# Channel attention of a fused two-block kernel: convolutions in the order q, k, cnn, v; norms by GpSimd's power, softmax of two keys by tanh

## What was changed

TensorE convolves in the order q, k, cnn, v instead of cnn, q, k, v. The q squares are summed inside the k convolution, the k squares and dot products inside the cnn convolution; they are now summed for both keys and both rows of a head on every partition, in six narrow groups of 8 passes instead of two, and the two channel-gate groups move into and behind the v convolution. The inverse norms are computed by GpSimd (`pow` with -0.5) instead of ScalarE's ln and exp. The softmax of two keys is 0.5 + 0.5 (tanh(a/2) - tanh(b/2)), a and b the scores less the larger one. With ln and exp go two table loads of ScalarE. The swap of the shares between partitions goes too. The copy of v goes in two halves. The preparation of later weights (`later`, five matmuls and five VectorE copies) moves from ahead of the softmax's end to behind the joining, where it takes the place of three of four filler matmuls.

```diff
@@ tensor
-            convolve(CNN)
             pe.wait_ge(qkv_ready, 1)
-            convolve(Q, range(TAPS - 1))
+            convolve(Q)
+            pe.wait_ge(qkv_ready, 2)
+            convolve(K, range(TAPS - 1))
             pe.wait_ge(loaded["pack_r"], 16)
-            pe.wait_ge(cg_ready, 1)
-            narrow(TINY_BANK, 0, part("ci1"), pooled[:]).then_inc(ci1_in, 1)
-            convolve(Q, (TAPS - 1,))
-            pe.wait_ge(qkv_ready, 2)
-            convolve(K, (0,))
-            pe.wait_ge(ci_ready, 1)
-            narrow(TINY_BANK, 1, part("ci2"), ci_hidden[:]).then_inc(ci2_in, 1)
-            convolve(K, range(1, TAPS))
+            pe.wait_ge(squares_ready, 1)
+            narrow(SUMS_BANK, slice(0, 1), part("phase_sum"), sums[:, 0:1])
+            narrow(SUMS_BANK, slice(1, 2), part("phase_sum_swap"), sums[:, 0:1]).then_inc(q_sums_in, 1)
+            convolve(K, (TAPS - 1,))
+            convolve(CNN, range(TAPS - 1))
+            pe.wait_ge(squares_ready, 2)
+            pe.wait_ge(dots_ready, 2)
+            narrow(SUMS_BANK, slice(2, 3), part("phase_sum"), sums[:, 1:2])
+            narrow(SUMS_BANK, slice(3, 4), part("phase_sum_swap"), sums[:, 1:2])
+            narrow(SUMS_BANK, slice(4, 8, 2), part("phase_sum"), sums[:, 2:4])
+            narrow(SUMS_BANK, slice(5, 8, 2), part("phase_sum_swap"), sums[:, 2:4][:, ::-1]).then_inc(sums_in, 1)
+            convolve(CNN, (TAPS - 1,))
             pe.wait_ge(qkv_ready, 3)
             convolve(V, range(TAPS - 1))
-            pe.wait_ge(squares_ready, 2)
-            pe.wait_ge(dots_ready, 2)
-            narrow(SUMS_BANK, 0, part("phase_sum"), sums[:, 0:3])
-            narrow(SUMS_BANK, 3, part("phase_sum_swap"), sums[:, 2:4]).then_inc(sums_in, 1)
+            pe.wait_ge(cg_ready, 1)
+            narrow(TINY_BANK, slice(0, 1), part("ci1"), pooled[:]).then_inc(ci1_in, 1)
             convolve(V, (TAPS - 1,))
+            pe.wait_ge(ci_ready, 1)
+            narrow(TINY_BANK, slice(1, 2), part("ci2"), ci_hidden[:]).then_inc(ci2_in, 1)
             mm(bank(PC_BANK), part("pc"), cg[:], start=True, stop=True).then_inc(pc_ready, 1)
-            (the later weights' matmuls, moved behind the joining)
-            keep_warm(WARM[7], TINY_BANK)
             pe.wait_ge(mix_ready, 1)
             for c in range(2):
+                pe.wait_ge(vs_ready, c + 1)
                 mm(quarter(bank(SI1_BANKS[c]), c), w_mix[:, 0:P], quarter(vs, c), start=True, stop=True).then_inc(si_ready, 1)
...
-            keep_warm(4, SI1_BANKS[0])
+            (the later weights' matmuls)
+            keep_warm(1, SI1_BANKS[0])
@@ scalar
+            act.wait_ge(qs_ready, 1)
+            fn(junk[0][:], qs[:], ACT.Square, accum_out=sums[:, 0:1]).then_inc(squares_ready, 1)
+            act.wait_ge(ks_ready, 1)
+            fn(junk[1][:], ks[:], ACT.Square, accum_out=sums[:, 1:2]).then_inc(squares_ready, 1)
             act.wait_ge(loaded["pack_r"], 16)
-            act.wait_ge(conv0_ready, 1)
+            act.wait_ge(conv0_ready, 3)
             fn(cg[:], bank(CONV_BANK[CNN]), ACT.Gelu, bias=part("dw_b"), accum_out=pooled[:]).then_inc(cg_ready, 1)
             act.wait_ge(ci1_in, 1)
             fn(ci_hidden[:], ps[:, TINY_BANK, 0:1], ACT.Gelu, bias=part("ci_b1"), scale=1.0 / (H * W)).then_inc(ci_ready, 1)
+            act.wait_ge(below_ready, 1)
+            fn(shares[:], below[:], ACT.Tanh, scale=0.5).then_inc(shares_ready, 1)
             act.wait_ge(ci2_in, 1)
             act.wait_ge(small_ready, 2)
             fn(gate[:], ps[:, TINY_BANK, 1:2], ACT.Tanh, bias=half_ci_b2[:], scale=0.5).then_inc(gate_ready, 1)
-            (squares of q; table(LOG_EXP); squares of k; Ln and Exp of the norms)
             act.wait_ge(conv0_ready, 4)
             act.wait_ge(gated_ready, 1)
-            fn(vs[:], bank(CONV_BANK[V]), ACT.Identity, scale=gate[:]).then_inc(vs_ready, 1)
-            act.wait_ge(peak_ready, 1)
-            fn(expo[:], scores[:], ACT.Exp, bias=low[:], scale=-1.0, accum_out=total[:]).then_inc(expo_ready, 1)
-            table(GELU)
+            for c in range(2):
+                fn(quarter(vs, c), quarter(bank(CONV_BANK[V]), c), ACT.Identity, scale=gate[:]).then_inc(vs_ready, 1)
@@ vector
+            dve.wait_ge(q_sums_in, 1)
+            v.tensor_scalar(q_norm[:], ps[:, SUMS_BANK, 0:2], EPS_NORM * EPS_NORM, None, ALU.max).then_inc(q_clipped, 1)
...
             dve.wait_ge(sums_in, 1)
-            (clip, scale, scores, low; after exp: reciprocal, prob, shuffle)
+            v.tensor_scalar(k_norm[:], ps[:, SUMS_BANK, 2:4], EPS_NORM * EPS_NORM, None, ALU.max).then_inc(k_clipped, 1)
+            dve.wait_ge(rq_ready, 1)
+            link(v.scalar_tensor_tensor(out=dots[:], in0=grid(ps[:, SUMS_BANK, 4:8], 2), scalar=part("temp"), in1=by_row(q_norm),
+                                        op0=ALU.mult, op1=ALU.mult))
+            dve.wait_ge(rk_ready, 1)
+            link(v.tensor_tensor(scores[:], dots[:], by_key(k_norm), ALU.mult))
+            link(v.tensor_tensor(peak[:], scores[:, :, 0], scores[:, :, 1], ALU.max))
+            v.tensor_tensor(below[:], scores[:], by_row(peak), ALU.subtract).then_inc(below_ready, 1)
+            dve.wait_ge(shares_ready, 1)
+            link(v.tensor_tensor(lead[:], shares[:, :, 0], shares[:, :, 1], ALU.subtract))
+            link(v.tensor_scalar(prob[:], lead[:], 0.5, 0.5, ALU.mult, ALU.add))
             for n, m in enumerate(stages):
                 v.tensor_scalar(after_attention[:, m], after_attention[:, m], prob[:, 0:1], None, ALU.mult).then_inc(own_ready, 1)
                 if n == 0:
-                    dve.wait_ge(shuffled, 2)
+                    dve.wait_ge(gate_ready, 1)
+                    v.tensor_scalar(gate[:], gate[:], 0.5, 0.5, ALU.mult, ALU.add).then_inc(gated_ready, 1)
                 dve.wait_ge(own_ready, n + 1)
-                v.scalar_tensor_tensor(out=w_mix[:, m], in0=w_mix[:, m], scalar=swapped[:, 1:2], in1=after_attention[:, m],
+                v.scalar_tensor_tensor(out=w_mix[:, m], in0=w_mix[:, m], scalar=prob[:, 1:2], in1=after_attention[:, m],
                                        op0=ALU.mult, op1=ALU.add).then_inc(mix_ready, 1)
...
             (the VectorE copies of the later weights now stand behind the sums y)
@@ gpsimd
             g.tensor_tensor(wide_w, wide_w, part("in_w").unsqueeze(1).broadcast_to(list(wide_w.shape)), ALU.mult).then_inc(wc_ready, 1)
+            pool.wait_ge(q_clipped, 1)
+            g.tensor_tensor(q_norm[:], q_norm[:], root[:], ALU.pow).then_inc(rq_ready, 1)
+            pool.wait_ge(k_clipped, 1)
+            g.tensor_tensor(k_norm[:], k_norm[:], root[:], ALU.pow).then_inc(rk_ready, 1)
             pool.wait_ge(loaded["pack_c"], 16)
             g.tensor_scalar(w_og[:], part("outw"), part("nrm_g"), None, ALU.mult).then_inc(wog_ready, 1)
```

More of the change, by code:

```diff
@@ L159, in build @@
         idle = sb("idle", [P, P])
[L160 to L163, removed]
+        pooled, ci_hidden, half_ci_b2, half_si_b2, gate = (
+            sb(n, [P, 1]) for n in ("pooled", "ci_hidden", "half_ci_b2", "half_si_b2", "gate"))
+        dots, scores, below, shares = (sb(n, [P, 2, 2]) for n in ("dots", "scores", "below", "shares"))
+        peak, lead, prob, q_norm, k_norm, root = (sb(n, [P, 2]) for n in ("peak", "lead", "prob", "q_norm", "k_norm", "root"))
+        sums = sb("sums", [P, 4])
         ps = ctx.enter_context(nc.psum_tensor("ps", [P, 8, 512], F32))
@@ L250, in build @@
         (rs_ready, tn_ready, xb_ready, bias_ready, qkv_ready, conv0_ready, cg_ready,
-         squares_ready, ks_ready, qs_ready) = map(sem, [
+         squares_ready, qs_ready, ks_ready) = map(sem, [
             "rs_ready", "tn_ready", "xb_ready", "bias_ready", "qkv_ready", "conv0_ready",
[L253 to L258, removed]
+            "cg_ready", "squares_ready", "qs_ready", "ks_ready"])
+        (qswap_ready, dots_ready, vs_ready, ci1_in, ci_ready, ci2_in, gate_ready, q_sums_in, sums_in, root_ready, q_clipped, k_clipped,
+         rq_ready, rk_ready, below_ready, shares_ready) = map(sem, [
+            "qswap_ready", "dots_ready", "vs_ready", "ci1_in", "ci_ready", "ci2_in", "gate_ready", "q_sums_in", "sums_in", "root_ready",
+            "q_clipped", "k_clipped", "rq_ready", "rk_ready", "below_ready", "shares_ready"])
+        (chain, gated_ready, own_ready, mix_ready, shuffled, pc_ready, pcb_ready, si_ready, sg_ready, sp_ready, tanh_ready, cm_ready,
          cat_ready, cgl_ready) = map(sem, [
-            "chain", "gated_ready", "scaled", "own_ready", "mix_ready", "shuffled", "pc_ready", "pcb_ready", "si_ready", "sg_ready", "sp_ready",
+            "chain", "gated_ready", "own_ready", "mix_ready", "shuffled", "pc_ready", "pcb_ready", "si_ready", "sg_ready", "sp_ready",
             "tanh_ready", "cm_ready", "cat_ready", "cgl_ready"])
@@ L335, in _, with narrow @@
             keep_warm(WARM[3], CONV_BANK[CNN])
-            def narrow(b, first, weights, data):
+            def narrow(b, cols, weights, data):
```

(72 more changed lines are left out.)

## What the kernel has to compute

```python
x = gelu(ln2d(conv1x1(inp, p1_w, p1_b), n1_g, n1_b))
x_cnn, attn_in = jnp.split(x, 2, axis=1)
x_cnn = gelu(dwconv3x3(x_cnn, dw_w, dw_b))
pooled = x_cnn.mean(axis=(2, 3), keepdims=True)
ch_ia = jax.nn.sigmoid(conv1x1(gelu(conv1x1(pooled, ci_w1, ci_b1)), ci_w2, ci_b2))
attn = attention_cc(attn_in, ch_ia, qkv_w, qkv_b, qdw_w, qdw_b, temp)
x_cnn = conv1x1(x_cnn, pc_w, pc_b)
sp_ia = jax.nn.sigmoid(conv1x1(gelu(conv1x1(attn, si_w1, si_b1)), si_w2, si_b2))
x_cnn = sp_ia * x_cnn
x = jnp.concatenate([x_cnn, attn], axis=1)
x = gelu(conv1x1(x, cat_w, cat_b))
...
# attention_cc
qkv = dwconv3x3(conv1x1(x, qkv_w, qkv_b), qdw_w, qdw_b)
q, k, v = jnp.split(qkv, 3, axis=1)
v = channel_attn * v
q = q / jnp.maximum(jnp.linalg.norm(q, axis=-1, keepdims=True), EPS_NORM)
k = k / jnp.maximum(jnp.linalg.norm(k, axis=-1, keepdims=True), EPS_NORM)
attn = jnp.einsum('bhcn,bhdn->bhcd', q, k) * temp
out = jnp.einsum('bhcd,bhdn->bhcn', jax.nn.softmax(attn, axis=-1), v)
```

## Baseline

| what | value |
|---|---|
| median of three runs | 75.97 us |
| profiled execution | 75.62 us, span 73.8 us |
| PE busy | 65.2 us (88%) |
| ACT busy | 44.9 us (61%) |
| DVE busy | 36.6 us (50%) |
| POOL busy | 6.7 us (9%) |
| from the first convolution to the first matmul after the softmax | 11.80 to 21.51 us |
| filler matmuls behind the joining (line 302) | 24.92 us, for 1.16 us |
| first matmul of the next norm (line 423) | 26.09 us |

### One profiled run, no edit

How to read it: one execution, slowest core, us unless ns; L and a number is a source line. 1 busy time by engine, 2 the same in 40 slices (tenths; PEclk the granted TensorE clock), 3 DMA queues, 4 the chain that set the end, 5 groups by cost and what they waited for, 6 DMA issues and landing times.

```text
span 73.8 us, 1810 instructions; the slowest of 8 cores (72.9 to 73.8 us)
## 1 busy us (share of the span) xinstructions
PE 65.2 (88%) x760; PEld 38.9 (53%) x760; DVE 36.6 (50%) x104; ACT 44.9 (61%) x77; POOL 6.7 (9%) x16
## 2 busy tenths in 40 slices
PE   5999997996998979999999999999898899979540
PEld 2575984562684837744856455434424335478310
DVE  4600529157488132343986001650998993794030
ACT  3305992458766496256972924825979899437930
POOL 7100770480000000000000000000000000000000
PEclk9999999999999999999999999999999999999999
DMA  0969997100000000000000000000000000000002
GB/s 9 209 125 291 366 303 269 62 9 0 0 0 13 0 0 0 0 0 0 0 0 4 0 9 0 0 9 0 0 0 0 0 9 0 0 0 9 0 0 80
DMA packets 1400, 3.28 MB, mean 44 GB/s; under 512 B 288, under 2 KB 800, under 8 KB 1392
## 3 DMA queue, kind: packets, MB, share of 16 engines
q1 hardware_dynamic: 1248, 3.02, 14.5%
q10 hardware_dynamic: 144, 0.15, 0.7%
HBM read 3.02 MB, written 0.15 MB: 43 GB/s over the span
## 4 chain that ended last, share of the span: by engine, by line
PE 61%; ACT 22%; DVE 9%; issue 2%; ACTq 1%; DVEq 0%
PE ps L504 8%; PE ps L349 6%; PE ps L309 5%; PE ps L495 5%; PE ps L534 3%; PE ps L313 3%; PE ps L458 3%; PE ps L519 3%; ACT dt L745 3%; PE ps L513 2%; PE ps L594 2%; PE ps L485 2%; PE ps L406 2%; DVE d_plain L923 2%; ACT L789 2%
## 5 line engine op out<-in xcount | busy, mean ns | idle before, releaser
L504 PE MATMUL ps<-x_tok,pack_d_sb 64*64 64x288 f32 x96 | 7.0, 412 | 0.1
L349 PE MATMUL ps<-xa,pack_q_sb 128*32 128x288 f32 x48 | 6.4, 406 | 0.5 <-DVE xb L839 0.5
L302 PE MATMUL ps<-idle 128*128 128x128 f32 x46 | 6.7, 283 | 0.0
L349 PE MATMUL ps<-xb,pack_q_sb 128*32 128x288 f32 x48 | 6.4, 407 | 0.0
L302 PEld LDWEIGHTS ps<-idle 128*128 128x128 f32 x46 | 5.8, 191 | 0.9 <-issue 0.6
L972 DVE SCALAR_TENSOR_TENSOR yb<-xc,pack_c_sb,zs 128x576 f32<-128x576 f32 x4 | 3.2, 815 | 5.9 <-ACT xc L737 5.9
L504 PEld LDWEIGHTS ps<-x_tok,pack_d_sb 64*64 64x64 f32 x96 | 3.2, 132 | 3.5 <-issue 2.2
L737 ACT ACTIVATE xc<-ps,pack_c_sb 128x576 f32<-128x576 f32 x4 | 3.0, 741 | 3.3 <-PE ps L504 3.3
L309 PE MATMUL ps<-const-bfloat16-1.0 128*128 128x512 bf16 (+1 forms) x12 | 4.2, 518 | 0.8 <-PEq L1198 0.8
L313 PE MATMUL ps<-sq,mean 128*128 128x288 f32 x12 | 3.9, 433 | 0.6 <-ACT sq L713 0.5
L745 ACT ACTIVATE dt<-ps,pack_c_sb 128x576 f32<-128x576 f32 x4 | 2.7, 738 | 2.5 <-PE ps L519 2.5
(11 more groups left out here) (198 smaller groups left out, 137.4 us busy)
## 6 DMA issues: line engine op xcount, KB each, us to landing
pack_r_sb<-pack_r SPq DMA_DIRECT2D x1, 966.5 KB, 9.5
pack_d_sb<-pack_d SPq DMA_DIRECT2D x1, 544.0 KB, 10.9
pack_q_sb<-pack_q SPq DMA_DIRECT2D x1, 424.0 KB, 6.7
pack_c_sb<-pack_c SPq DMA_DIRECT2D x1, 373.5 KB, 11.3
pack_b_sb<-pack_b SPq DMA_DIRECT2D x1, 330.0 KB, 5.6
pack_x_sb<-pack_x ACTq DMA_DIRECT2D x1, 144.0 KB, 2.4
pack_x_sb<-pack_x SPq DMA_DIRECT2D x1, 144.0 KB, 2.3
out<-fin SPq DMA_DIRECT2D x2, 72.0 KB, 1.7
```

What stands on the lines that cost most here:

```text
L302: mm(ps[:, b, 0:P], idle[:], idle[:], start=True, stop=True)
L349: last = mm(bank(CONV_BANK[g], HALF, slice(C * t, C * (t + 1))), weights[:, k, a], (xb if a else xa)[:, HH * c + k:HH * (c + 1) + k, 0:G], ...
L504: last = mm(bank(2 * SLOT[d] + kind, HALF, part_rows(h)), w_conv[rows, k, block], window(d, k)[rows], start=(begins and k == 0), stop=(k = ...
```

## Measured

New time over old: 0.9954, so close to no change.

The changed kernel takes 75.69 us in the median, against 76.03 us for the kernel before in the same series (20 runs of each); the ratio is 0.9954, with a 95% interval of 0.9935 to 0.9973. By the ratio that is 0.35 us less, and between 0.20 and 0.49 us by the interval. The medians are over all 20 runs and the ratio leaves out slow ones, among them two of the changed kernel at 79.4 and 79.6 us, where the cores of one die had a mean granted clock of 0.89 to 0.94, while the highest run of the kernel before was 77.43 us. The profiled execution took 75.40 us with a span of 73.6 us.

What follows compares the result with a forecast made beforehand. The start of the first matmul behind the softmax, 21.51 us before, was taken to set the time; earlier sums, mostly given back through the gate, put it near 21.1 us, 0.35 to 0.4 us earlier: 75.62 us, 8 in 10 between 75.1 and 76.4.

Steps and rivals of the forecast that it cites:

- The table load before: ScalarE before the change: a 1.28 us table load holds up the squares of k, and TensorE idles 0.71 us for them.
- The q sums and the k sums: TensorE after the change: idles about 0.4 us before q's sums and 0.8 us before k's, which start near 17.1 us.
- The gate comes last: End of stage: cnn's gelu near 18.8, hidden unit near 19.45, tanh near 19.7, shares ready to be formed at 19.95 us.
- the last 1.12 us: Shares to first matmul behind the softmax: 1.12 us as before, with the gate's 0.15 us put in and the shuffle out.
- The power's slack: GpSimd's k power: about 0.5 us of slack before the tanh waits; at 1.8 us or more, time is 76.5 us.
- The later weights cost nothing: Behind the joining: the later weights replace fillers and their copies end before they are needed, so no cost.

## Looking back

### Why the prediction was right, and where it was off

**The direction and the size.** The forecast was 75.62 us, 0.35 us under before, in the middle of 75.1 to 76.4 us; 75.69 us was measured, the ratio 0.9954 (0.9935 to 0.9973). The gain lies in the stage from the first convolution to the first matmul behind the softmax: it fell from 9.71 to 9.19 us, while the rest kept its 49.8 us. Its main cause is the order of the convolutions: with q and k first, the sums of k and of the dot products start 5.33 us after the first convolution instead of 6.47 us, and 0.62 us of these 1.14 us are given back before the matmul (3.86 in place of 3.24 us). The forecast had put that matmul 0.35 to 0.4 us earlier. So the time agrees better than the stage it was worked out from: the stage gave 0.12 to 0.17 us more than forecast, and the time gave 0.17 us less than the stage; that the two cancel is luck.

**What made the 0.52 us.** Three things that hold together. With the convolutions put back in the order cnn, q, k, v and the arithmetic new, the stage was 10.02 us, so the order is worth 0.83 us: the k sums start 5.33 us after the first convolution instead of 6.40 us, and 0.24 us of that is given back behind them, where the gate comes last. The new arithmetic in the old order is a loss, 10.02 against 9.71 us: the k sums start only 0.07 us earlier (6.40 against 6.47 us), and from there to the matmul stand 3.62 in place of 3.24 us. With two table loads put back into the new order, ahead of cnn's gelu, the stage was 10.18 us, so loads at that place would take the gain away; ln and exp themselves were not run in the new order. With the later weights' matmuls put back ahead it was 9.48 us, so their move is needed for 0.29 us of the gain. The copy of v in two halves was not put back by itself; the first half takes 0.38 us and the whole took 0.48 us, so it is worth about 0.1 us (an estimate from these rows).

**The table load before.** The forecast began with the load of 1.28 us that holds up the squares of k and leaves TensorE idle for 0.71 us. The reading is right, but the load was worth next to nothing there: the dot products ended at 18.10 us and the sums started at 18.27 us, 0.17 us later, and in the changed kernel, where the dot products release the sums, this distance is 0.15 us (17.41 to 17.56 us).

**The q sums and the k sums.** The forecast had TensorE idle about 0.4 us for q's squares, start the k sums 5.3 us after the first convolution, and see them released by the dot products. The trace has 5.33 us, released by the dot products. Right. The idle time the trace writes before the q sums is 0.26 us and before the k sums 0.64 us, against 0.4 and 0.8 us.

**The gate comes last.** The forecast ran the rest through cnn's gelu, the hidden unit and the tanh, with shares formed at 8.15 us after the first convolution and the matmul at 9.3 us; the trace has 8.02 and 9.19 us. The step that missed in its mechanism is the last 1.12 us, taken over from before as if `w_mix` still ended it. The first part of `w_mix` was complete at 21.13 us, and the matmul waited until 21.42 us for the copy of v, because the gate, whose tanh ended at 20.48 us, was scaled only at 20.66 us, behind the first product of the shares on VectorE. Had `w_mix` ended it, the matmul would have started near 21.19 us (an estimate, with the 0.06 us from `w_mix` to the matmul in the trace with the old order). The way through the gate is some 0.23 us longer, and the tail came out at 1.17 us; that this lies 0.05 us from the forecast is luck.

**The power's slack.** The forecast gave the k power about 0.5 us of slack before the tanh of the shares would wait for it instead of for the gate's hidden unit. The power took 0.69 us, the scores were done at 19.78 us and the tanh started at 19.82 us. With both powers taken out the scores waited 0.75 us for ScalarE and the stage was 9.12 instead of 9.18 us. So beside a power of 0.69 us no slack was left and 0.06 us was lost; this term was mis-sized, and the forecast did not say how long it took the power itself to be. For a power of 1.8 us or more it put the matmul 0.5 us later than before; 1.1 us more than measured would push the stage from 9.19 to about 10.3 us, 0.6 us past before (an estimate from the measured stage).

**The later weights cost nothing.** Right: from the matmul behind the softmax to the end the cores took 49.77 to 49.80 us, against 49.79 to 49.83 us. The forecast took the move as free, which it is, but not as a gain: with the later weights put back ahead the stage was 0.29 us longer.

**What the forecast did not see.** It counted q as copied as soon as its convolution is done. On VectorE the copy stands behind the preparation of weights from `pack_r` (a packed block of weights that arrives by DMA), which before had 1.99 us to spare ahead of the q copy, since cnn came first. Core 5 of the changed kernel waited 1.26 us for `pack_r`, copied q 0.65 us late and had a stage of 9.82 us; in 32 cores of four kernels with this order 13 were held up by 0.1 to 1.0 us, 11 of them by the wait for `pack_r`, in 24 cores with the old order none. Core 5 had started early and still reached the matmul behind the softmax at 21.29 us, before the slowest core's 21.42 us, so its hold-up did not make this execution longer. With the preparation put behind the q copy all eight cores had 9.18 to 9.19 us, in an execution whose arrivals would have cost at most about 0.15 us anyway, so the cure is plausible but not shown.

**What stays open.** The stage gave 0.52 us and the time 0.35 us (0.20 to 0.49). The hold-up on single cores can take back a part in other executions; no trace of the changed kernel shows it. The first convolution also started later in the changed kernel's profiled execution (11.31 to 12.23 us) than before (10.98 to 11.80 us), but in the six other kernels, whose front part is the changed one's, cores ranged from 10.99 to 13.65 us; whether the change moved it can't be told from one execution of each. The reason for these different starts is open too; in the executions traced at 76.6 to 77.5 us the cores that started after 13 us had the longest spans.

### What to carry to other kernels

When producers are reordered, follow each engine's program order up to the first use: what stood behind slack (here the preparation of weights behind a DMA) can become the new wait, on some cores and in some executions only. Slow arithmetic on a side engine can be worth having when it takes table loads out of the engine whose order then becomes free; by itself it may lose, here 0.31 us. Before moving real work off TensorE, see how long the idle stretch gets that it leaves: here 0.58 us was harmless and 1.99 us cost about 5 us, and four stretches of 0.5 to 0.9 us cost one core of eight about 4 us in the kernel with two table loads put back.

### What the runs showed of the hardware

A stretch of 1.99 us without matmuls, just before 22 us, was followed by a granted clock of 0.50 until about 35 us on the slowest core and a time of 82.34 us; with fillers that left 0.87 us of it idle the clock stayed at 1.00. In the kernel with two table loads put back, one core of eight fell to 0.50 near 23 us behind stretches of 0.55, 0.64, 0.87 and 0.52 us without matmuls, and took 53.7 us for the rest in place of 49.8 us; a core with much the same stretches did not.

Two table loads of 1.28 us followed each other at a distance of 1.29 us, and the next gelu started 1.29 us after the second. The Trainium skill, "ScalarE: Activation LUTs", section "What ACT_TABLE_LOAD costs", gives about 1283 ns for a load, which the trace confirms, and a drain of about 1380 ns beside it, about 2.66 us a switch. Here two loads together took 2.58 us, so the measurement decides: no such drain stood between the loads or between the second and the gelu.

GpSimd's power on two elements per partition took 0.69 to 0.72 us. On three cores of these traces VectorE's product of 128 columns, 0.28 us elsewhere, took 1.52 us beside a GpSimd multiplication that had started 0.06 to 0.15 us before it and itself took 1.50 to 1.59 us, against 1.41 us elsewhere; the timeline of core 1 of the kernel with the later weights ahead:

```profile
14.10 1.56 POOL L1067 TENSOR_TENSOR pack_d_sb<-pack_d_sb 128x576 f32<-128x576 f32 x1 [2.68 <-DMA pack_d_sb<-pack_d]
...
14.22 1.52 DVE L850 TENSOR_SCALAR w_f<-pack_r_sb 128x128 f32<-128x128 f32 x1
...
15.67 0.44 DVE L854 COPY qs<-ps 128x288 f32<-128x288 f32 x1
```

The product ends with the multiplication, and the q copy and the stage (10.01 us in place of 9.48 us) go with it. The Trainium skill, "GPSIMD Engine Reference", section "1. Specifications", says that GpSimd shares its interfaces to SBUF with VectorE, with contention for VectorE instructions of some kinds; the trace agrees, with 1.52 us beside 0.28 us, though it does not show of which kind this product is.
